# Attention core of a language-model tower: products with the values for two steps at once, turned tiles in two buffers of eight units

### What does this kernel compute?

```python
qkv = x @ Wqkv + bqkv                      # x: (4, 512, 256), layer-normed
q, k, v = heads(qkv)                       # 16 heads of 16
scores = jnp.einsum('bhqd,bhkd->bhqk', q, k) * scale
scores = scores + rel_pos_bias[rel][None, None]
probs = jax.nn.softmax(scores, axis=-1)    # no mask: 512 keys for each query
out = jnp.einsum('bhqk,bhkd->bhqd', probs, v)
```

### What does the change do?

The first-layer core keeps its own code; in the second core the units of two steps (eight units) go into one buffer, and one `mix` takes both: 16 products of 256 columns, 32 times instead of 64. Of the two buffers of eight units, the second is laid over the memory of `qk_parts`, so the copies of units 8 and 9 first wait until all stores of q and k have landed. In the sync engine's queue, the stores of the last sequence go ahead of the loads of the second sequence. `mix` follows the turning of the fourth unit of the next pair.

```diff
+        else:
+            n = 2 * D // P * PARTS * SEQ
+            self.memory = ctx.enter_context(nc.sbuf_tensor(f"{name}_qk_parts", [P, 2, 4, SEQ], F32))
+            self.parts = (self.memory[:].rearrange("p a j t -> p (a j t)").bitcast(BF16)[:, 0:n]
+                          .rearrange("p (m x t) -> p m x t", m=2 * D // P, x=PARTS))
...
+    def wait_parts_free(self, engine):
+        for s in self.stored:
+            engine.wait_ge(s, 16 * STORES * SEQS)
...
+    PAIRS = TPS // 2
...
-        prob_t = st.sb("prob_t", [P, 2, 4, SEQ], F32)
+        prob_t = (st.sb("prob_t", [P, 2, 4, SEQ], F32), stacks.memory)
...
+                for m in range(2 * D // P):
+                    stacks.store(sp, SEQS - 1, m)
                 stacks.wait_stored(sp, 1)
                 stacks.load(sp, 1)
                 output.load(sp)
-                for m in range(2 * D // P):
-                    stacks.store(sp, SEQS - 1, m)
...
-                def mix(step):
-                    b, g, i, _ = unit(4 * step)
-                    pe.wait_ge(act_copied, count(2 * step + 2))
-                    pe.wait_ge(dve_copied, count(2 * step + 2))
-                    if i == 0 and step:
-                        pe.wait_ge(o_left, count(step // TPS))
-                    tiles = width[i] // P
-                    for kt in range(tiles):
+                def mix(pair):
+                    b, g, i, _ = unit(8 * pair)
+                    pe.wait_ge(act_copied, count(4 * pair + 4))
+                    pe.wait_ge(dve_copied, count(4 * pair + 4))
+                    if i == 0 and pair:
+                        pe.wait_ge(o_left, count(pair // PAIRS))
+                    for kt in range(TPS):
                         for j in range(4):
                             last = nc.tensor.matmul(
-                                ps_o[32 * j:32 * j + 32, i * P:(i + 1) * P], v_rows[:, TPS * b + kt, 4 * g + j, :],
-                                prob_t[:, step % 2, j, kt * P:(kt + 1) * P], start=kt == 0, stop=kt == tiles - 1)
+                                ps_o[32 * j:32 * j + 32, i * P:(i + 2) * P], v_rows[:, TPS * b + kt, 4 * g + j, :],
+                                prob_t[pair % 2][:, :, j, kt * P:(kt + 1) * P], start=kt == 0, stop=kt == TPS - 1)
                     last.then_inc(mixed, 1)
...
-                    if n % 4 == 3 and n >= 4:
-                        mix(n // 4 - 1)
+                    if n % 8 == 3 and n >= 8:
+                        mix(n // 8 - 1)
...
-                mix(UNITS // 4 - 1)
+                mix(UNITS // 8 - 1)
...
-                    if n >= 8:
-                        act.wait_ge(mixed, count(n // 4 - 1))
-                    nc.scalar.activation(prob_t[:, n // 4 % 2, n % 4, 0:width[i]], ps_t[n % BANKS][:, 0:width[i]], ACT.Copy
+                    if n in (8, 9):
+                        stacks.wait_parts_free(act)
+                    if n >= 16:
+                        act.wait_ge(mixed, count(n // 8 - 1))
+                    nc.scalar.activation(prob_t[n // 8 % 2][:, n // 4 % 2, n % 4, 0:width[i]], ps_t[n % BANKS][:, 0:width[i]], ACT.Copy
                                          ).then_inc(act_copied, 1)
...
-                    act.wait_ge(mixed, count(TPS * group + TPS))
+                    act.wait_ge(mixed, count(PAIRS * group + PAIRS))
```

More of the change, by code:

```diff
@@ L668, in __init__ @@
         self.shifted = shifted
-        self.parts = ctx.enter_context(nc.sbuf_tensor(f"{name}_qk_parts", [P, 2 * D // P, PARTS, SEQ], BF16))
+        if shifted:
+            self.parts = ctx.enter_context(nc.sbuf_tensor(f"{name}_qk_parts", [P, 2 * D // P, PARTS, SEQ], BF16))
+        else:
[3 more added lines that the diff above has]
+                          .rearrange("p (m x t) -> p m x t", m=2 * D // P, x=PARTS))
         self.stored = [Stage.new_semaphore(nc, f"{name}_stored{m}") for m in range(2 * D // P)]
@@ L1181, in copy_out @@
                     dve.wait_ge(turned, count(n + 1))
-                    if n >= 8:
-                        dve.wait_ge(mixed, count(n // 4 - 1))
-                    nc.vector.tensor_copy(prob_t[:, n // 4 % 2, n % 4, 0:width[i]], ps_t[n % BANKS][:, 0:width[i]]
+                    if n in (8, 9):
+                        stacks.wait_parts_free(dve)
+                    if n >= 16:
+                        dve.wait_ge(mixed, count(n // 8 - 1))
+                    nc.vector.tensor_copy(prob_t[n // 8 % 2][:, n // 4 % 2, n % 4, 0:width[i]], ps_t[n % BANKS][:, 0:width[i]]
                                           ).then_inc(dve_copied, 1)
```

### Where does the old version spend its time?

One profiled execution on the slowest core, in us unless ns is written; L12 is line 12 of the kernel. 1 busy time (PEld: TensorE's weight loads), 2 busy tenths in 40 slices (PEclk: granted clock), 3 DMA queues, 4 the chain that ended last, 5 costly groups with the idle time before them and its releaser, 6 DMA issues. The chain is left out here.

```text
span 1278.8 us, 23957 instructions
## 1 busy us (share of the span) xinstructions
PE 1005.2 (79%) x8166; PEld 739.4 (58%) x8167; DVE 677.0 (53%) x1917; ACT 593.4 (46%) x1127; POOL 221.8 (17%) x329
## 2 busy tenths in 40 slices
PE   0004839888774299999999749599999999599998
PEld 0003703333364199999999637477777777254554
DVE  2448667777375511111111086799999994733431
ACT  2344315666632043233232243699999994322221
POOL 5003005433431122232222120020000000200000
PEclk9999959999985599999999969799999999799999
DMA  8990974310092265555555239824040002000000
GB/s 309 427 398 26 298 217 117 108 52 2 2 289 74 83 218 174 185 180 173 192 172 192 94 129 274 235 69 101 2 101 3 2 3 58 1 17 0 16 17 17
DMA packets 79851, 160.72 MB, mean 126 GB/s; under 512 B 18956, under 2 KB 59476, under 8 KB 76436
## 3 DMA queue, kind: packets, MB, share of 16 engines
q1 hardware_dynamic: 75252, 147.27, 35.6%
q0 software_dynamic: 4512, 12.33, 3.0%
HBM read 124.90 MB, written 34.47 MB: 125 GB/s over the span
## 5 line engine op out<-in xcount | busy, mean ns | idle before, releaser
L1878 ACT ACTIVATE experts_h_t<-experts_ps_h,b1c 128x128 f32<-128x128 f32 x312 | 89.0, 368 | 223.2 <-PE experts_ps_h L1830 223.2
L1131 ACT ACTIVATE attn_core_prob<-attn_core_neg,attn_core_row_min 128x512 f32<-128x512 f32 x256 | 173.8, 718 | 3.6 <-DVE attn_core_row_min L1175 3.6
L1175 DVE CUSTOM_DVE_ANT_0 attn_core_neg<-attn_core_ps_s,neg_rel 128x512 f32<-128x512 f32 x256 | 168.7, 681 | 12.4 <-PE attn_core_ps_s L1075 10.6
L1084 PE MATMUL attn_core_ps_t<-ident,attn_core_prob 128*128 128x128 f32 x1024 | 159.3, 278 | 0.6 <-ACT attn_core_prob L1131 0.4
L1830 PEld LDWEIGHTS experts_ps_h<-experts_x_t,feed_w_of 128*128 128x128 f32 x1248 | 146.6, 193 | 2.5 <-issue 0.6
L1830 PE MATMUL experts_ps_h<-experts_x_t,feed_w_of 128*128 128x128 f32 x1248 | 146.9, 276 | 0.3 <-DVE experts_x_t L1899 0.3
L1841 PE MATMUL experts_ps_y<-w_all,experts_h_t 128*128 x624 | 141.0, 379 | 0.0
L1084 PEld LDWEIGHTS attn_core_ps_t<-ident,attn_core_prob 128*128 128x128 f32 x1024 | 118.6, 142 | 36.0 <-ACT attn_core_prob L1131 25.2
L966 DVE CUSTOM_DVE_ANT_0 attn_core_junk<-attn_core_ps_s,neg_causal 128x384 bf16<-128x384 f32 (+3 forms) x256 | 113.6, 485 | 42.8 <-PE attn_core_ps_s L841 41.6
L1841 PEld LDWEIGHTS experts_ps_y<-w_all,experts_h_t 128*128 128x128 f32 x624 | 115.6, 190 | 14.2
L922 ACT ACTIVATE attn_core_prob_t<-attn_core_ps_t 128x1024 f32<-128x1024 f32 (+1 forms) x96 | 83.9, 878 | 68.2 <-PE attn_core_ps_t L865 67.1
(11 more groups left out here) (241 smaller groups left out, 1583.1 us busy)
## 6 DMA issues: line engine op xcount, KB each, us to landing
feed_w_of<-in_L_ffn_w SPq DMA_DIRECT2D x39, 1024.0 KB, 4.9
embed_ring<-in_L_tok_weight SPq DMA_DIRECT2D x16, 2000.0 KB, 15.1
qk_scratch<-attn_qk_parts SPq DMA_DIRECT2D x32, 384.0 KB, 4.4
attn_q<-qk_scratch SPq DMA_DIRECT2D x6, 1536.0 KB, 9.3
attn_k<-qk_scratch SPq DMA_DIRECT2D x6, 1536.0 KB, 15.8
qk_scratch<-attn_qk_parts SPq DMA_DIRECT2D x32, 256.0 KB, 4.3
w_all<-in_L_ffn_w SPq DMA_DIRECT2D x8, 1024.0 KB, 11.9
qk_scratch<-attn_qk_parts SPq DMA_DIRECT2D x32, 128.0 KB, 5.1
```

The costliest lines, as they stand in the source:

```text
L1084: last = nc.tensor.transpose(ps_t[n % BANKS][:, kt * P:(kt + 1) * P], prob[:, slot, kt * P:(kt + 1) * P], ident[:])
L1131: nc.scalar.activation(prob[:, slot, 0:width[i]], neg[:, slot, 0:width[i]], ACT.Exp, bias=row_min[:, slot:slot + 1], scale=-1.0).then_inc( ...
L1175: nc.vector.tensor_tensor_reduce(neg[:, slot, 0:width[i]], ps_s[n % BANKS][:, 0:width[i]], neg_bias[:, lo:lo + width[i]], 1.0, BIG, ALU.ad ...
L1878: last = nc.scalar.activation(h_t[:, s, m, :], ps_h[s][m // PER_BANK][:, m % PER_BANK, :], ACT.Relu, bias=b1c[:, bass.ds(e * HC + m, 1)])
```

### What were the times without the change?

| what | value |
|---|---|
| three runs | 1276.58, 1281.77, 1283.45 us |
| profiled execution | 1280.6 us, its span 1278.8 us |
| granted clock, mean | 0.932 of full |
| second attention core | about 813 to 1068 us of the span |
| busy in 880 to 930 us: PE, DVE, ACT | 50.00, 47.85, 47.45 of 50 us |
| DMA share in the same stretch | 0.15 |
| L1097 (mix): matmul entries, median duration | 2048, 273 ns |
| ACT waiting at L1146 (`leave_psum`) for L1097 | 7.0 us, 16 times |
| PE weight loads of L1084 waiting for ACT's exponential | 24.1 us, 124 times |
| PE weight loads of L1097 with "issue" ahead of them | 19.5 us, 61 times |

### What was expected?

The prediction took the loop of TensorE, ScalarE and VectorE in the second core as the bound. To the earlier 1281 us it added +12 us likely for the loops and +4 us for the start, predicting 1298 us, range 1279 to 1309.

### Faster or slower?

Run time went up by 1.8%.

The changed kernel takes 1302.84 us, median of four runs (1301.26 to 1305.20), against 1281.08 us for the kernel before (four runs, 1276.58 to 1283.45). The recorded ratio is 1.0175, with a 95% interval of 1.0158 to 1.0193 (the two medians alone give 1.0170). The forecast was 1298 us, slower.

What follows compares the result with a forecast made beforehand.

Steps and rivals of the forecast that it cites:

- ScalarE can work no further ahead, so a longer block becomes its idleness: Second core, behind each mix: ScalarE's next copy or bank exit stays equally far behind, so 0.75 us longer block becomes idleness.
- Halving the blocks saves issue, not streaming: Mix on TensorE: 32 wider blocks for 64; new block about 1.8 us against 2.04, TensorE gaining some 0.5 us per eight units.
- The way to a faster kernel that the forecast weighed: Mix block: better overlapping streams, near 1.2 us, some 0.45 us less per loop, 1272 us; faster by over 0.5% had chance 0.14.
- The size of the loop: Second core, eight units: 3.79 + 0.75 + 2 x 1.72 = 7.98 us against 7.58, so 0.4 us more.
- perhaps 0.5 more still: Loop with the output bank's exit and the copy of heads, no longer hidden in a wait: perhaps 0.5 us more.
- Queues would absorb some: Over the second core's 32 loops: queues absorb part of the added time, +12 us likely instead of +16 at most.
- The sum of +16 us: Second core's loops together: 32 x 0.4 + 16 x 0.2 = +16 us at most.
- The start: Second core's start: copy of unit 8, wanted at 823.8, waits for the last 12 stores, landing near 828: +4 us.

### Why was the prediction right, and where its sum was off?

**The main cause.** The core is a ring of three engines, and the products with the values are time in which TensorE turns no exponentials and hence gives ScalarE nothing to copy. That pause went from 1.02 us every four units (one unit is 128 queries by 512 keys of one head) to 1.87 us every eight, and ScalarE has less than that of other work in hand. ScalarE waited 36.1 us for TensorE in the core, against 14.4 us before, and the core went from 252.9 to 274.4 us, which is the loss of the whole kernel (1302.8 against 1281.1 us). Two kernels with the same products of 128 columns, one with them after every four units and one with them in one block after every eight, took 1283.2 and 1304.0 us. The products of 256 columns in two blocks of half the length took 1279.1 us; the kernel before took 1281.9 us beside it, and the difference is within noise.

**ScalarE can work no further ahead, so a longer block becomes its idleness.** This was the step that carried the forecast, and it held. The wait in front of its copy went from 0.17 or 0.25 us to 1.10 us, that at the exit of the output bank (ScalarE's copy of it out of PSUM) from 0.32 to 1.04 us. With one score product more ahead of each block the turning resumed some 0.2 us later, 32 times, and the kernel was 6.6 us slower again, although VectorE no longer waited for scores. What stopped ScalarE is read from its program and the trace: behind two exponentials stands the copy of a unit that is not yet turned, and it cannot pass that copy. The waits that the trace lists for the turning on TensorE are for exponentials, none for a copy that frees a bank, so no lack of PSUM banks shows here, and eight units of room in SBUF did not help. Another order of ScalarE's instructions was not tried.

Whether ScalarE alone sets the pace stays open. VectorE copies the odd units, and its wait for scores grew as much, from 10.6 to 33.4 us; where scores came earlier it waited for turned tiles instead (33.7 us from 835 to 1085 us). What the runs show is that both stand behind TensorE's block.

The Trainium skill ("Perfetto Trace Analysis", "Optimization Strategy") advises finding the gaps on the most contended engine and making what they wait for start sooner or complete faster. In this trace three engines come close: from 840 to 1030 us TensorE is shown busy for all 190 us before the change, VectorE for 181.63 and ScalarE for 181.07. Seen from ScalarE the trace agrees: the change made what it waits for complete later, and it was busy 165.77 us in that stretch after.

**Halving the blocks saves issue, not streaming.** It held, and the issue it saves is smaller than was thought. 64 entries of 128 columns and 32 entries of 256 columns took 1.88 and 1.87 us. So nothing is paid for each product at this size, and doubling the width saves nothing. What is saved is a part paid once in each block: from 1.02 us for half the columns and 1.87 us for all of them it is 2 x 1.02 - 1.87 = 0.17 us. A block also starts 0.31 us after the score product ahead of it (908.69 to 909.00), where a turning follows one after 0.22 us, which makes some 0.09 us more. The forecast gave TensorE 0.5 us in eight units, about twice what these two make. It could not use even those, as it then stood waiting for exponentials: its weight loads waited 58.5 us for them, where the core before had 25.2 us. The way to a faster kernel that the forecast weighed, a block of near 1.2 us, did not come about: it was 1.87 us.

The Trainium skill ("TensorEngine Tiling (Array Packing)", "Instruction Overhead") states an overhead of about 60 cycles for each matmul, and that one of a single column has the latency of one of 60. None of the products with the values has so few columns, so no run here tests it on them. At 128 and 256 columns, with four column groups side by side, 32 entries more for the same columns made the block 0.01 us longer.

**The size of the loop.** The forecast had 7.98 us for eight units and 0.2 us more in the loops with the exit of the bank. The trace has 8.12 us, 0.54 more than the 7.58 us before, and for those loops 8.84 against 8.10 us before (4.31 + 3.79), 0.74 more. The term that was too small is mostly the block: the forecast reckoned 1.8 us from its rows and took the increase as 0.75, where it was 0.85; the other 0.04 us lie in the units between two blocks. The forecast also put the loop with the exit at "perhaps 0.5 more still" and then summed 0.2 for it, without a reason for either. That the trace has 0.74 - 0.54 = 0.20 us is luck.

**Queues would absorb some.** This step failed. The sum of +16 us was marked down to +12 us for it. Nothing was absorbed, and +16 us was no upper bound: 16 x (0.54 + 0.74) us makes +20.5 us, and the core grew by 21.5 us.

**The start.** Four us were forecast for the wait for the last stores before the second buffer can be used; it took 0.93 us. The forecast paced the 12 stores at the 15.9 us that its row gave for them in the kernel before. That row held only nine of them; all twelve took 17.81 us, while the loads of the second sequence were in flight. Ahead of the loads they were issued in 8.82 us. From 810 to 822 us 300 GB/s moved (the loads began at 819.2 us), where the kernel before moved 241 GB/s from 814 to 830 us. That the loads were what slowed the stores fits this, and was not tested by itself. All that lies in the buffers and the start costs 0.14% together, by the kernel that has them but the steps and products of the kernel before (1283.2 against 1281.9 us).

The two misses have opposite signs: too little in the loop, by some 8 us, and too much at the start, by 3 us. That is why 1298 us stood 5 us from the measured 1302.8 us.

### What carries over to other kernels?

In a ring of engines that are all over 90% busy, ask of a merged block how long it keeps the next engine without input, and compare that with the work this engine still has in hand: here a pause of 1.0 us left ScalarE idle for 0.2 to 0.3 us, and one of 1.9 us for 1.0 to 1.1 us, 32 times. Larger buffers behind a stage did not help here, as the next engine was held by the order of its own instructions. Before matmuls are made wider, look whether they cost more than their columns: the same columns in twice as many entries took the same time here.

### What did the runs show of the hardware?

Products of fp32 with 32 output rows each, on four column groups, run at 29 ns for an entry of 128 columns (1.88 us / 64) and 58 ns for one of 256 (1.87 us / 32), though a single entry is shown with a duration of 273 or 379 ns. For all four groups together that is no faster for wide products than for narrow ones, and cutting a block in two costs only some 0.15 us, counted from its first product to the turning behind it (2 x 1.00 or 1.01 us against 1.87).
